# Two routed expert stages: one-hot gather and scatter products replaced by rows sorted through memory

## The chip, the cores and the metric

The kernel runs on one core of a Trainium2 chip: TensorE (PE), VectorE (DVE), ScalarE (ACT), GpSimd (POOL) and SyncE (SP), which here only issues transfers, and 16 DMA engines between the chip's memory and the on-chip buffers. The metric is the device time of one launch in microseconds (us), the median of several runs.

## The reference

A block of six stages on x of 8 x 64 rows (512 tokens) of 512 numbers, each added to x after a normalization: A cross attention over 1601 context rows, B an RWKV layer, C a mixture of experts, D a second cross attention, E a state space layer, F a second mixture of experts. Only C and F matter here.

```python
# C: 8 experts, 512 -> 1024 -> 512; the second choice sees the first one's output
residual = x; boost = x
for i in range(2):
    eo = selected_expert(boost, topk_idx[:, :, i])     # relu(x W1 + b1) W2 + b2
    outs.append(eo)
    if i == 0: boost = boost + 0.5 * eo
fused = sum(topk_vals[:, :, i] * outs[i])
return layer_norm(residual + fused, gamma, beta)
# F: 8 experts, 512 -> 2 x 512 -> 512, the two best of each token
hidden = silu(h[..., :D]) * h[..., D:]                 # h = x up_proj
out = einsum('ne,enh->nh', gate, hidden @ down_proj)
```

## The kernel before

Tokens lie as 4 tiles of 128 rows (`x`, `h_tok`). The router gives each token its choices as one-hot rows `c_oh`. An expert's tokens are put into tiles of 128 places, each tile of one expert. With 512 choices and 8 experts 11 tiles always suffice (`TILES_C`); C makes two rounds of 11, one for each choice, and F one round of 15 (`TILES_F`) for both choices. Unfilled places are computed too.

Routing: `ranks` (L659) counts on TensorE, by 14 small products, how many tokens of each expert come before each token; `places` on VectorE turns that into the list of each tile's expert (`c_te`, which SyncE reads to know which weights to load) and into each token's place `c_slot`. `places_everywhere` (L671) spreads the places over all partitions.

A tile: `gather` multiplies the tokens, split into two half-precision parts, with a 0/1 matrix that VectorE makes (L693, 32 matmuls), ScalarE copies the rows to `c_xg`; `products` (L705, 32 f32 matmuls) make the hidden layer; `down_halves` (24 half-precision matmuls, in the helper `group`, L413; C) or `down` (L732, 4 f32 matmuls; F) make the output rows; `scatter` (L713, 8 matmuls) adds them, as two parts again, through the transposed 0/1 matrix to four sums that stay in PSUM for the round. In C the sums start as the bias rows (L788), in F as x (L814). For C's down product ScalarE (L1259) and VectorE (L1969) split a tile's 128x4096 second weights into two parts `c_w2`, of which there is one buffer.

TensorE's order in a tile is products of j, gather of j+1, scatter of j-1, down of j. The first tile and the last two are written out, those between run in a loop of two tiles a turn (`pe.Fori`). Each tile ends with a drain that counts `slot_free`. SyncE loads a tile's weights in two parts (4096 columns, then the rest) into one of two slots of `wbuf`, each part as it comes free. After a round VectorE takes the four sums: half of them into `c_acc` (the second round's input), weighted into `c_res`. All engines run on their own and wait on semaphores; banks of PSUM go round in rings that the code numbers by `filled` and `emptied`.

Of the kernel before, what the change touches and what calls it, by code (L numbers as in the profile page):

```python
# [15 lines left out]
P = 128  # L16
# [98 lines left out]
def perceiver_kernel(nc, t, stages="ABCDEF"):  # L115

    with ExitStack() as ctx:
# [109 lines left out]

        def half(n, c=None):

            v = ar.take(n // 2).bitcast(F16)  # L230
            return v if c is None else v.rearrange("p (c n) -> p c n", c=c)

        c_acc, c_res = ar.take(NT * D, NT), ar.take(NT * D, NT)
        c_hid = ar.take(8 * P, 8)
        c_h1, c_h2, c_e, c_rows = (ar.take(4 * P, 4) for _ in range(4))
        c_xg = ar.take(C * P, C)
        c_hi, c_lo = half(NT * D, NT), half(NT * D, NT)
        c_ohi, c_olo = half(D), half(D)
        c_sel = half(NT * P, NT)
        c_selT = half(N)  # L240
        c_const = ar.take(3 * P + 17)
        c_iota, c_before, c_all = (c_const[:, P * j:P * (j + 1)] for j in range(3))
        c_j, c_p = c_const[:, 3 * P:3 * P + 16], c_const[:, 3 * P + 16:3 * P + 17]
        c_rk = ar.take((NT + 1) * EXPERTS, NT + 1)
        c_diag = ar.take(NT * P, NT)
        c_bc = ar.take(2 * N, 2)
# [3 lines left out]
        c_wcol = ar.take(2)  # L250
# [3 lines left out]
        c_ohT = ar.take(N)  # L254
        c_b2 = ar.take(D)
        c_w2 = hi_lo(ar.take(8 * D), 8)
        c_hid16 = hi_lo(ar.take(8 * P), 8)
        c_sum, c_w, c_nmx = stat(4), stat(8), stat(4)
        c_tl, c_tend, c_tst, c_place = stat(8), stat(8), stat(8), stat(1)
        c_slot = stat(8).rearrange("p (k t) -> p k t", k=2)  # L260

# [97 lines left out]
        diag_made, split_made = sem("diag_made"), sem("split_made")  # L359
        gather_made, out_split, scattered = sem("gather_made"), sem("out_split"), sem("scattered")  # L360
        shifted = sem("shifted")
        relu_made = sem("relu_made")
        w2_hi, w2_split, hid_hi, hid_split = sem("w2_hi"), sem("w2_split"), sem("hid_hi"), sem("hid_split")
        tiles_known, wcol_made, hid_made = sem("tiles_known"), sem("wcol_made"), sem("hid_made")
# [13 lines left out]
        def held(eng):  # L378
# [7 lines left out]
        SLOTS = ([("A", 0, 4), ("B", 1, 4), ("B", 2, 4), ("B", 3, 4)] + [("C", 4 + e, 2) for e in range(2 * TILES_C)]  # L386
                 + [("D", 26, 4), ("D", 27, 4), ("E", 28, 2)] + [("F", 29 + e, 2) for e in range(TILES_F)])
# [16 lines left out]
        def _(pe):  # L404
# [246 lines left out]
            def ranks(ring, chosen):  # L651

                bank = ring.claim(pe)
                for i in range(NT + 1):
                    parts = [(c_all, chosen[:, m, :]) for m in range(min(i, NT))]
                    if i < NT:
                        parts.append((c_before, chosen[:, i, :]))
                    for m, (a, b) in enumerate(parts):
                        mm = nc.tensor.matmul(ps[:, bank, EXPERTS * i:EXPERTS * (i + 1)], a, b, start=(m == 0),  # L659
                                              stop=(m == len(parts) - 1))  # L660
                ring.fill(mm)

            diags = [0]

            def places_everywhere(ring):

                diags[0] += 1
                pe.wait_ge(diag_made, diags[0])
                bank = ring.claim(pe)
                for i in range(NT):  # L670
                    mm = nc.tensor.matmul(ps[:, bank, P * i:P * (i + 1)], c_all, c_diag[:, i, :], start=True, stop=True)  # L671
                ring.fill(mm)

            tiles_done = [0]

            def tiles(n_tiles, first_slot, up, down_chunks, w2_at, start_sums, gate=False, ahead=None):

                g0 = fillsS.n
                t0 = tiles_done[0]
                banks = [(fillsV.n + i) % 4 for i in range(NT)]
                pe.wait_ge(ringV.emptied, fillsV.n)
                start_sums(banks)

                def gather(j):
                    pe.wait_ge(gather_made, j + (t0 + 1))
                    bank = ringS.claim(pe)
                    for c in range(C):  # L690
                        for i in range(NT):
# [6 lines left out]
                def products(j, k):  # L698

                    for half_of in range(2):  # L700
                        bank = ringS.claim(pe)
                        for f in range(4):
                            o = 4 * half_of + f
                            for c in range(C):
                                mm = nc.tensor.matmul(ps[:, bank, P * f:P * (f + 1)], up(k)[:, c, P * o:P * (o + 1)],  # L705
                                                      c_xg[:, c, :], start=(c == 0), stop=(c == C - 1))
                        ringS.fill(mm)

                def scatter(j, last=False):
                    pe.wait_ge(out_split, j + (t0 + 1))  # L710
# [55 lines left out]
                if ahead:  # L766
                    ahead[1]()
# [1711 lines left out]
```

## Time and profile before

| | us |
|---|---|
| median of 3 runs | 2523.11 (2520.73 to 2523.35) |
| profiled execution, its time | 2532.75 |
| profiled execution, its span | 2530.9 |
| TensorE busy | 2222.0 |
| VectorE / ScalarE / GpSimd busy | 1344.3 / 897.1 / 603.4 |

The span runs from the first to the last instruction of the profiled execution; its time holds a little more at both ends. A busy share is an average over stages with different limits. TensorE works in 88% of the span, but a stage's length is set by what ends last there, which the views by stretch and the chain of waits show.

### The profile page before, as it was taken

The page shows a single profiled execution, that of the slowest core. Times are in us where ns is not written, and L with a number is a line of the kernel's source. Part 1 is how long each engine was busy: PE and PEld are TensorE (multiplying, and loading weights), DVE is VectorE, ACT ScalarE, POOL GpSimd, SP SyncE. Part 2 cuts the span into 40 slices and gives each one's busy share as a digit, 9 for nine tenths or more (in the row PEclk, how much of TensorE's full clock was granted, in tenths as well). Part 3 has the DMA queues.
Part 4 walks back from the last instruction along what each step waited for, and adds up shares of the span by engine and source line. Part 5 has one row for each costly group of instructions (what it writes and reads, how often), then busy time and mean ns, then how long its engine had stood idle before and what let it go on. Part 6 is the DMA issues. An engine that isn't in the chain of part 4 may idle for free.

```text
span 2530.9 us, 32921 instructions
## 1 busy us (share of the span) xinstructions
PE 2222.0 (88%) x12908; PEld 1295.2 (51%) x12908; DVE 1344.3 (53%) x2735; ACT 897.1 (35%) x1529; POOL 603.4 (24%) x236
## 2 busy tenths in 40 slices
PE   7988989898898967797899799699998687778998
PEld 3545555454555543344677577443443233246776
DVE  4545455554545569533444445513415879964554
ACT  3544353454535334110454345310123443411222
POOL 3353361534436200000000000000001179930000
PEclk9999999999999979797899899899988579888999
DMA  5022020201201040100765466556820000005563
GB/s 200 1 79 66 14 79 1 79 22 58 79 1 56 1 166 0 67 0 12 280 244 199 189 247 258 221 207 228 305 107 7 0 0 0 1 15 203 218 215 117
DMA packets 65081, 268.48 MB, mean 106 GB/s; under 512 B 5264, under 2 KB 36240, under 8 KB 51520
## 3 DMA queue, kind: packets, MB, share of 16 engines
q1 hardware_dynamic: 64960, 266.81, 29.0%
q8 instruction: 82, 1.34, 0.2%
q14 instruction: 39, 0.32, 0.0%
HBM read 265.75 MB, written 1.05 MB: 105 GB/s over the span
## 4 chain that ended last, share of the span: by engine, by line
PE 65%; DVE 11%; issue 7%; ACT 7%; POOL 6%; DMA 3%; SPq 1%; POOLq 0%; ACTq 0%; DVEq 0%
PE ps L413 33%; PE ps L705 11%; ACT arena L1099 3%; PE ps L693 3%; PE ps L881 2%; PE ps L713 2%; PE ps L732 2%; DMA wbuf<-in_ctxT 2%; PE ps L491 2%; POOL arena L1463 2%; DVE arena L1590 2%; PE ps L844 2%; POOL arena L1474 2%; POOL arena L1422 2%; PE ps L519 1%
## 5 line engine op out<-in xcount | busy, mean ns | idle before, releaser
L413 PE MATMUL ps<-arena,wbuf 128*128 128x400 f16 (+2 forms) x1920 | 453.9, 390 | 18.0 <-issue 13.7
L413 PE MATMUL ps<-wbuf,arena 128*128 128x512 f16 (+2 forms) x1408 | 351.0, 406 | 5.2 <-DVE arena L1590 4.5
L413 PEld LDWEIGHTS ps<-arena,wbuf 128*128 128x128 f16 (+1 forms) x1920 | 218.5, 117 | 232.9 <-issue 130.1
L705 PE MATMUL ps<-arena,wbuf 128*128 128x128 f32 x2368 | 280.9, 281 | 20.3 <-issue 20.3
L705 PEld LDWEIGHTS ps<-arena,wbuf 128*128 128x128 f32 x2368 | 274.3, 196 | 41.6 <-issue 41.6
L1422 POOL TENSOR_TENSOR arena<-arena,cols 128x1601 f32<-128x1601 f32 x64 | 181.4, 2856 | 355.7 <-DVE small L1627 355.1
L1590 DVE SCALAR_TENSOR_TENSOR arena<-ps,arena 128x512 f16<-128x512 f32 (+2 forms) x236 | 140.2, 631 | 225.2 <-ACT arena L1052 225.2
L413 PEld LDWEIGHTS ps<-wbuf,arena 128*128 128x128 f16 (+2 forms) x1408 | 150.8, 110 | 191.9 <-issue 50.1
L1590 DVE SCALAR_TENSOR_TENSOR wbuf<-ps,wbuf 128x400 f16<-128x400 f32 (+3 forms) x256 | 137.9, 575 | 175.3 <-ACT wbuf L1052 174.5
L1052 ACT ACTIVATE wbuf<-ps 128x400 f16<-128x400 f32 (+3 forms) x256 | 120.9, 511 | 199.8 <-PE ps L413 198.0
L1029 ACT ACTIVATE arena<-ps 128x512 f32<-128x512 f32 (+1 forms) x116 | 74.8, 646 | 319.9 <-PE ps L413 104.3
L1052 ACT ACTIVATE arena<-ps 128x512 f16<-128x512 f32 (+2 forms) x236 | 117.8, 549 | 183.0 <-PE ps L413 182.9
L993 PE MATMUL ps<-arena,cols 128*128 128x512 f32 x256 | 132.7, 669 | 43.8 <-POOL arena L1474 35.2
L1463 POOL TENSOR_TENSOR arena<-arena,wbuf 128x1024 f32<-128x1024 f32 x64 | 148.9, 2359 | 66.3 <-DVE arena L2197 63.2
L503 PE MATMUL ps<-cols,arena 128*128 128x128 f32 (+1 forms) x832 | 117.6, 297 | 51.0 <-ACT arena L1099 50.4
L1491 POOL COPY arena<-arena 128x256 f32<-128x256 f32 x16 | 10.0, 658 | 619.2 <-DMA arena<-in_ctxT 554.9
L413 PE MATMUL ps<-arena 128*128 128x512 f16 (+3 forms) x592 | 148.8, 407 | 6.2 <-issue 5.5
L1620 DVE CUSTOM_DVE_ANT_0 arena<-ps,arena 128x400 f32<-128x400 f32 (+1 forms) x256 | 134.0, 568 | 11.5 <-PE ps L491 11.5
L503 PEld LDWEIGHTS ps<-cols,arena 128*128 128x128 f32 (+1 forms) x832 | 103.0, 154 | 71.9 <-ACT arena L1099 60.0
L1373 ACT ACTIVATE ps<-arena,small 128x512 f32<-128x512 f32 x128 | 83.1, 682 | 136.2 <-DVE arena L2223 117.7
L993 PEld LDWEIGHTS ps<-arena,cols 128*128 128x128 f32 x256 | 52.5, 213 | 123.1 <-issue 71.6
L1099 ACT ACTIVATE arena<-arena,small 128x1601 f32<-128x1601 f32 x64 | 103.9, 1624 | 30.3 <-DVE small L1627 30.3
(287 smaller groups left out, 3193.0 us busy)
## 6 DMA issues: line engine op xcount, KB each, us to landing
wbuf<-in_wC SPq DMA_DIRECT2D x22, 2052.0 KB, 7.3
wbuf<-in_wC SPq DMA_DIRECT2D x22, 2048.0 KB, 7.3
wbuf<-in_wF SPq DMA_DIRECT2D x15, 2048.0 KB, 7.6
wbuf<-in_ctx SPq DMA_DIRECT2D x48, 512.0 KB, 7.7
arena<-in_ctxT SPq DMA_DIRECT2D x24, 800.0 KB, 6.4
wbuf<-in_wF SPq DMA_DIRECT2D x15, 1024.0 KB, 4.9
wbuf<-in_wB SPq DMA_DIRECT2D x12, 1024.0 KB, 9.0
wbuf<-in_ctxT SPq DMA_DIRECT2D x14, 800.0 KB, 8.1
```

What stands on the lines that cost most here:

```text
L413: mm = nc.tensor.matmul(out(bank), a, b, start=(k == 0), stop=(k == len(pairs) - 1))
L503: mm = nc.tensor.transpose(ps[0:n, bank, P * j:P * (j + 1)], a_S[:, p % 2, P * kt:P * kt + n], ident)
L693: mm = nc.tensor.matmul(ps[:, bank, P * c:P * (c + 1)], rows_of[:, i, P * c:P * (c + 1)], c_sel[:, i, :], start=(i == 0 and m == 0), stop= ...
L705: mm = nc.tensor.matmul(ps[:, bank, P * f:P * (f + 1)], up(k)[:, c, P * o:P * (o + 1)], c_xg[:, c, :], start=(c == 0), stop=(c == C - 1))
L993: mm = nc.tensor.matmul(ps[:, Y_BANK, :], ident, e_hC[:, 2 * (j % 4) + n, :], start=(m == 0 and n == 0), stop=(m == STEPS - 1 and n == 1))
L1052: nc.scalar.activation(out, part(bank), ACT.Copy, scale=scale).then_inc(hi_made, 1)
L1099: nc.scalar.activation(a_S[:, p % 2, :], a_S[:, p % 2, :], ACT.Exp, bias=a_nm[:, p:p + 1], accum_out=a_rs[:, p:p + 1]).then_inc(probs_made, 1)
L1373: ins = nc.scalar.activation(ps[:, 2 * (j % 2) + n, :], e_de[:, c, :], ACT.Exp, scale=e_negA[:, a:a + 1])
L1422: nc.gpsimd.tensor_tensor(a_bias[:, p % 2, :], a_dist, col("slopes")[:, p:p + 1].broadcast_to([P, S2]), ALU.mult).then_inc(bias_made[p % 2 ...
L1463: nc.gpsimd.tensor_tensor(e_h[:, 2 * (j % 4):2 * (j % 4) + 2, :], dx, e_rows_of("B", j).rearrange("p (n k) -> p n k", n=2), ALU.mult).then ...
L1590: V.scalar_tensor_tensor(out=lo, in0=part(bank), scalar=scale, in1=hi, op0=ALU.mult, op1=ALU.subtract).then_inc(ring.emptied, 1)
L1620: ringV.empty(V.tensor_tensor_reduce(a_S[:, r, lo:hi], ps[:, bank, 0:hi - lo], a_bias[:, r, lo:hi], 1.0, -3e38, ALU.add, ALU.max, a_mx[:, ...
```

## The change

The places are now used as row numbers in memory. VectorE casts them to integers (`c_index`), GpSimd writes each token's row with an indirect transfer to its place in `moe_in`, a tensor in the chip's memory (`send`), one transfer for each 128 tokens: 4 in each round of C, 8 in F. ScalarE's queue loads all of a round's rows back in three transfers (tile 0, tiles 1 to 3, the rest) into `c_xt`, which holds the round. A tile's rows are then transposed on TensorE (4 transposes) in place of the gather. The output rows go to `moe_out` by a store on ScalarE's queue, and when the round's last store has landed GpSimd fetches each token's row with an indirect transfer into `c_back` (`fetch`), from which VectorE adds them. `moe_in` is filled once, at the start, with context rows by two transfers on SyncE's queue.

Around that: the ranks are counted in two products for all tiles, with running sums on VectorE (`ranked_rows`); both rounds of C are ranked at the start; the bias rows get banks of their own; the first parts `c_hid16` get a second buffer; the down product of a tile stands behind the products of the next; w2 is split after the output of the tile before; rounds are written out without loops; the weights' two parts have semaphores of their own.

TensorE:

```diff
+            def tiles(q0, n_tiles, down, early):
+                def rows_turned(q):
+                    j = place_of(q)
+                    if j in TILE_GROUPS:
+                        pe.wait_ge(tiles_in[TILE_GROUPS.index(j)], 16 * (min(q // TILES_C, 2) + 1))
                     bank = ringS.claim(pe)
                     for c in range(C):
-                        for i in range(NT):
-                            for m, rows_of in enumerate((c_hi, c_lo)):
-                                mm = nc.tensor.matmul(ps[:, bank, P * c:P * (c + 1)], rows_of[:, i, P * c:P * (c + 1)],
-                                                      c_sel[:, i, :], start=(i == 0 and m == 0),
-                                                      stop=(i == NT - 1 and m == 1))
+                        mm = nc.tensor.transpose(ps[:, bank, P * c:P * (c + 1)], c_xt[:, j, P * c:P * (c + 1)], ident)
...
-                def scatter(j, last=False):
...
+                for q in range(q0, end):
+                    if q + 1 < end:
+                        products(q + 1)
+                    if q + 2 < end:
+                        rows_turned(q + 2)
+                    down(q)
```

ScalarE (`first` is `w2_upper(0)` in C's first round, `after(q)` is `w2_upper(q + 1)` in C):

```diff
+                def rows_out(q):
+                    if q >= 2:
+                        act.wait_ge(tile_out[q % 2], 16 * (q // 2))
+                    from_bank(c_rows[:, q % 2, :], whole, ACT.Copy, scale=scale)
+                    act.wait_ge(ringS.emptied, takes.off + takes.n)
+                    j = place_of(q)
+                    act.dma_start(moe_out[P * j:P * (j + 1), :], c_rows[:, q % 2, :]).then_inc(tile_out[q % 2], 16)
+
+                act.wait_ge(rows_sent, 16 * NT * (min(q0 // TILES_C, 2) + (1 if q0 < 2 * TILES_C else 2)))
+                cuts = TILE_GROUPS + (n_tiles,)
+                for g in range(3):
+                    a, b = cuts[g:g + 2]
+                    act.dma_start(c_xt[:, a:b, :], moe_in[P * a:P * b, :].rearrange("(j p) d -> p j d", p=P)) \
+                        .then_inc(tiles_in[g], 16)
+                if first:
+                    first(q0)
+                rows_turned()
+                hidden(q0)
+                rows_turned()
+                end = q0 + n_tiles
+                for q in range(q0, end):
+                    if q + 1 < end:
+                        hidden(q + 1)
+                    if q + 2 < end:
+                        rows_turned()
+                    rows_out(q)
+                    after(q)
```

GpSimd in stage C, and the waits of SyncE's loads of the second weights there:

```diff
+                for i in range(NT):
+                    send(h_tok, i, i)
...
+                all_out(TILES_C - 1)
+                for i in range(NT):
+                    fetch(i, TILES_C)
+                pool.wait_ge(slots_made, 2)
+                for i in range(NT):
+                    pool.wait_ge(acc_made, i + 1)
+                    send(c_acc, i, NT + i)
+                all_out(2 * TILES_C - 1)
+                for i in range(NT):
+                    fetch(NT + i, TILES_C)
...
+                def down(q):
+                    if q >= 2:
+                        sp.wait_ge(w2_split, 2 * (q - 1))
+                        sp.wait_ge(ringS.emptied, fill_at["up", q - 2])
+                    down_load(q, t["wC"], q // TILES_C, SLOT)
```

On TensorE, in the middle of a round of C, before: one tile of the loop (L705 products, L693 gather, L713 scatter, L413 down product; the register rows belong to the loop).

```order
L741 ISA
L96 REGISTER_ALU
L705 MATMUL ps<-arena,wbuf 128x128 x16
L96 REGISTER_ALU
L705 MATMUL ps<-arena,wbuf 128x128 x16
L693 MATMUL ps<-arena 128x128 x32
L713 MATMUL ps<-arena 128x512 x8
L413 MATMUL ps<-arena 128x512 x24
```

The same engine in the changed kernel, the end of C's first round and the first tile of the second (L693 is now the products, L678 the transposes, L424 the down product):

```order
L678 MATMUL ps<-cols,arena 128x128 x4
L424 MATMUL ps<-arena 128x512 x24
L693 MATMUL ps<-arena,wbuf 128x128 x32
L424 MATMUL ps<-arena 128x512 x48
L678 MATMUL ps<-cols,arena 128x128 x4
L693 MATMUL ps<-arena,wbuf 128x128 x32
L678 MATMUL ps<-cols,arena 128x128 x4
```

The gather's 32 and the scatter's 8 matmuls are gone, 4 transposes stand in their place, and nothing of the loop is left; the down products of a round's last two tiles (the row of 48) follow each other with no products between.

On ScalarE, at the start of C's first round in the changed kernel, up to the first store (L1187 loads of a round's rows, L1212 the first part of w2, L979 copies out of PSUM, L1226 and L1233 the hidden layer, L1181 the store):

```order
L1187 DMA arena<-moe_in 128x512
L1187 DMA arena<-moe_in 128x3x512
L1187 DMA arena<-moe_in 128x7x512
L1212 ACTIVATE arena<-wbuf 128x2048 x2
L979 ACTIVATE arena<-ps 128x512
...
L979 ACTIVATE arena<-ps 128x512 x2
L1181 DMA moe_out<-arena 128x512
L1212 ACTIVATE arena<-wbuf 128x2048 x2
```

ScalarE issued no transfer before; the split of w2 stood ahead of a tile's hidden layer, and now stands behind the output of the tile before.

On GpSimd, in stage C of the changed kernel (L1462 `send`, L1484 the shift of x, which alone stood here before, L1467 `fetch`):

```order
L1462 DMA moe_in<-hn,arena 1920x512 x4
L1484 TENSOR_TENSOR x<-x,rows 128x512 x4
L1467 DMA arena<-moe_out,arena 128x512 x4
L1462 DMA moe_in<-arena 1920x512 x4
L1467 DMA arena<-moe_out,arena 128x512 x4
```

Sixteen indirect transfers stand now where there was none, the middle eight between the two rounds.

## Rows read from the trace of the kernel before

**Rows 1.** Page: the chain that ended last, shares of the span by engine.
```profile
PE 65%; DVE 11%; issue 7%; ACT 7%; POOL 6%; DMA 3%; SPq 1%; POOLq 0%; ACTq 0%; DVEq 0%
```

**Rows 2.** Stretches: length, busy us per engine, then granted clock, DMA share, GB/s.
```profile
24.00:57.00 33.00, 30.87 (x127) 14.27 (x126) 14.99 (x17) 13.84 (x20) 20.78 (x5) 0.95 0.35 106
1188.75:1217.57 28.82, 19.55 (x81) 14.07 (x81) 9.39 (x29) 0.70 (x2) 0.00 (x0) 0.50 0.61 247
1202.00:1217.57 15.57, 10.69 (x41) 5.85 (x41) 4.97 (x9) 0.70 (x2) 0.00 (x0) 0.50 1.00 425
1217.57:1409.33 191.76, 183.18 (x1400) 138.76 (x1400) 90.09 (x143) 94.48 (x164) 0.00 (x0) 0.97 0.60 226
1409.33:1432.33 23.00, 13.72 (x57) 7.53 (x57) 10.43 (x17) 2.38 (x5) 0.00 (x0) 0.66 0.45 183
1432.33:1616.31 183.98, 176.54 (x1368) 132.27 (x1368) 86.99 (x125) 93.68 (x162) 0.00 (x0) 0.99 0.61 229
1616.31:1624.20 7.89, 1.90 (x9) 0.70 (x8) 5.89 (x9) 2.37 (x3) 0.00 (x0) 1.00 0.87 336
2264.85:2301.31 36.46, 22.13 (x101) 17.35 (x101) 14.71 (x49) 0.60 (x1) 0.00 (x0) 0.55 0.42 173
2301.31:2520.73 219.42, 211.81 (x1640) 165.80 (x1640) 118.03 (x258) 52.69 (x88) 0.00 (x0) 1.00 0.51 187
2520.73:2526.62 5.89, 1.90 (x8) 0.70 (x8) 3.76 (x7) 1.26 (x2) 0.00 (x0) 1.00 0.00 0
```

**Rows 3.** Stretches: one tile of C, from products to products.
```profile
1252.54:1269.55 17.01, 16.14 (x128) 12.05 (x129) 8.07 (x12) 9.05 (x17) 0.00 (x0) 1.00 0.67 249
```

**Rows 4.** Timeline of TensorE: the same tile, and a down product of F.
```profile
1252.54 7.41 PE L705 MATMUL ps<-arena,wbuf 128*128 128x128 f32 x64 [0.45 <-issue]
1259.79 1.95 PE L693 MATMUL ps<-arena 128*128 128x128 f16 x32
1261.57 1.89 PE L713 MATMUL ps<-arena 128*128 128x512 f16 x8
1263.30 5.38 PE L413 MATMUL ps<-arena 128*128 128x512 f16 x24
...
2355.21 3.60 PE L732 MATMUL ps<-wbuf,arena 128*128 128x512 f32 x8
```

**Rows 5.** Groups by line: busy us, mean ns of one | idle before.
```profile
L503 PE MATMUL ps<-cols,arena 128*128 128x128 f32 (+1 forms) x832 | 117.6, 297 | 51.0 <-ACT arena L1099 50.4
L788 PE MATMUL ps<-arena 8*128 8x512 f32 x16 | 14.3, 1073 | 12.1 <-DVE arena L1887 12.1
L1233 ACT ACTIVATE arena<-ps 128x512 f16<-128x512 f32 x22 | 13.1, 597 | 139.4 <-PE ps L413 139.4
L1259 ACT ACTIVATE arena<-wbuf 128x2048 f16<-128x2048 f32 x44 | 81.6, 1910 | 0.0
L1969 DVE SCALAR_TENSOR_TENSOR arena<-wbuf,arena 128x2048 f16<-128x2048 f32 x44 | 98.9, 2289 | 9.1 <-ACT arena L1259 7.4
L1452 POOL TENSOR_TENSOR arena<-arena 128x512 f32<-128x512 f32 x8 | 10.1, 1268 | 132.8 <-ACT arena L1337 132.8
L1422 POOL TENSOR_TENSOR arena<-arena,cols 128x1601 f32<-128x1601 f32 x64 | 181.4, 2856 | 355.7 <-DVE small L1627 355.1
```

**Rows 6.** Transfers: issue ns min/median/max on SyncE, us to landing; the output's store.
```profile
L2255 SPq DMA_DIRECT2D wbuf<-in_wC x44: 332/338/1382, 1199.3 to 1584.1; - x44
DMA to landing us min/median/max: 7.1/7.3/22.1
...
out<-x SPq DMA_DIRECT2D x1, 1024.0 KB, 3.9
```

**Rows 7.** Timeline at the start of C: the tile list on VectorE, the first products.
```profile
1195.57 0.20 DVE L1851 COPY arena<-ps 128x40 f32<-128x40 f32 x1 [5.09 <-PE ps L659]
...
1198.17 0.17 DVE L1872 TENSOR_SCALAR arena<-arena 128x11 int32<-128x11 f32 x1
...
1217.57 9.61 PE L705 MATMUL ps<-arena,wbuf 128*128 128x128 f32 x64 [0.73 <-issue]
```

More of the change, by code:

```diff
@@ L249, in perceiver_kernel @@
         c_te = ar.take(2 * 16, 2)
-        c_wcol = ar.take(2)
+        c_index = ar.take(2 * NT).bitcast(U32)
         c_oh = ar.take(3 * NT * 8).rearrange("p (k t e) -> p k t e", k=3, t=NT)
@@ L653, in ranks @@
                 bank = ring.claim(pe)
[L654 to L660, printed above, removed]
@@ L661, in ranks @@
-                ring.fill(mm)
[L663 to L669, printed above, removed]
-                for i in range(NT):
[L671 to L688, printed above, removed]
+                for n, counted in enumerate((c_before, c_all)):
+                    at = NT * EXPERTS * n
+                    mm = nc.tensor.matmul(ps[:, bank, at:at + NT * EXPERTS], counted, flat(chosen), start=True, stop=True)
@@ L736, in step @@
-                def step(j, k, slot_count, first=False, last=False):
-                    pe.wait_ge(slot_in[k % 2], slot_count)
-                    if first:
-                        pe.wait_ge(ringS.emptied, g0 + 1)
-                    else:
-                        pe.wait_ge(ringS.emptied, j * 4 + (g0 + (2 if ahead and last else 0)))
-                    products(j, k)
-                    if not last:
-                        gather(j + 1)
-                    if not first:
-                        scatter(j - 1)
-                    if gate:
-                        pe.wait_ge(hid_made, j + 1)
-                        down(j, k)
-                    else:
-                        down_halves(j)
-                    pe.drain().then_inc(slot_free, 1)
@@ L1995, in stage_c @@
-                moments(c_res)
+                chosen(0)
+                chosen(1)
+                for i in range(NT):
+                    bank = ringV.take(dve)
+                    V.scalar_tensor_tensor(out=c_acc[:, i, :], in0=ps[:, bank, :], scalar=0.5, in1=h_tok[:, i, :],
+                                           op0=ALU.mult, op1=ALU.add)
+                    ringV.empty(V.scalar_tensor_tensor(out=c_res[:, i, :], in0=ps[:, bank, :], scalar=weight(0, i),
+                                                       in1=h_tok[:, i, :], op0=ALU.mult, op1=ALU.add))
@@ L1996, in stage_c @@
+                chain.wait()
+                for i in range(NT):
+                    dve.wait_ge(rows_back[NT + i], 16)
+                    link(V.scalar_tensor_tensor(out=c_res[:, i, :], in0=c_back[:, NT + i, :], scalar=weight(1, i),
+                                                in1=c_res[:, i, :], op0=ALU.mult, op1=ALU.add))
+                    chain.done(V.bn_stats(ln_st[:, 6 * i:6 * i + 6], c_res[:, i, :]))
+                moments(c_res, begun=True)
                 for i in range(NT):
```

524 lines of the change are left out of this document (247 added, 277 removed).

## The prediction

> **What bounds the kernel now.** I read the chain that ended last first: TensorE carries 65% of it [rows 1]. So I cut the three routed passes out with the view of busy time by stretch: for each pass from its first product to the end of its last down product, and the stretches around them [rows 2]. The reader is to see two kinds. In the passes TensorE is busy 183.18 of 191.76 us, 176.54 of 183.98 and 211.81 of 219.42, at the full granted clock almost throughout: TensorE is the limit, the DMA engines are at 0.51 to 0.61. In the five stretches between (28.82, 23.00, 7.89, 36.46 and 5.89 us) little or nothing runs beside the chain, so each link counts. One tile shows the make-up [rows 3, 4]: products for 7.25 us from start to start, gather 1.78, scatter 1.73, down products 5.38, and 0.87 of gap.
>
> **Inside the passes.** Gather and scatter go; four transposes come, which the profile has: 117.6 us of busy time over 832 transposes of the same 128x128 form is 0.14 each in the overlap, 0.18 where they follow each other, so 0.7 for four [rows 5]. The drain and the loop's branch between tiles go too. A tile of C becomes 7.25 + 0.7 + 5.38 = 13.35 us. In F, whose down product takes 3.60 [rows 4], it becomes 7.25 + 0.7 + 3.6 = 11.55.
>
> Does anything else need longer? In C one buffer holds the split w2, so from the end of a down product to the next there is a chain: ScalarE copies the rows out (0.60), issues their store (taken as 0.34, SyncE's price), splits the first half (1.91), VectorE the lower halves (2 x 2.29), and about 0.15 of hand-over: 7.6 us [rows 5, 6]. TensorE does products and transposes meanwhile, 7.95. So the chain is covered, by 0.4 us only. The last tile of a round has no products left to cover it: there the 7.6 us are bare, and the last down product starts after an idle array. After such a pause the granted clock was 0.50, and the first products took 9.61 instead of 7.41 [rows 2, 4, 7]; I give the last down product 7.3, between 5.38 and twice that.
>
> Round 1: first products 9.6, the bias rows of the second choice 3.6 (half of a pass's 14.3/2 us at half clock [rows 5]), transposes 0.7, nine tiles 120.1, then 7.25 + 5.4 + 7.6 + 7.3: 161.6, which is 30.2 less than 191.76. Round 2 without the bias rows: 158.0, 26.0 less. F: 9.6 + 0.7 + 13 x 11.55 + 7.25 + 2 x 3.6 = 174.9, 44.5 less. Sum: -100.7.
>
> **The links between.** Two prices are new. *p*: how long GpSimd takes to issue one indirect transfer of 128 rows. No row has one. From below it is a plain transfer of 128 rows on SyncE, 0.34; from above GpSimd's 2.86 on a wide row. I take 1.3, its operation on a tile of the same 128x512 shape (1.27) [rows 5, 6]. *L*: from issue to landing of 256 KB. The output's 1024 KB take 3.9 on an idle queue; at the 425 GB/s that the engines reach when full, 768 KB of that is 1.8, so L lies between 2.1 and 3.9; I take 2.5, since the parts are small and their rows short [rows 2, 6].
>
> Start of C (28.82 now): transposes and two count products 1.9, VectorE's copy, four running sums and the tile list 3.6 (2.8 of it as now [rows 7]), slots 0.7, four sends and landing 4p + L = 7.7: 14 us. ScalarE then issues three loads, and queued behind its wait stand the first w2 split (3.8) and the copy of the first rows, so the first product comes at about 21, if the sends are not held up. They share the DMA engines with the first four weight loads, of which the last landed after 22.1 us while the engines stood at 1.00 [rows 2, 6]; if these go first, it comes at 34. I take 28: -0.8.
>
> Round boundary (23.00 now): copy and store issue 0.9, L, four fetches 4p + L, sum 0.75, last send p + L, load L, transposes and copy at half clock 1.8: 13.4 + 5p = 19.9, -3.1. VectorE's c_res and w2_lower stand behind its wait for the rows, but the first needs of them come after two tiles' products.
>
> End of C (7.89 now): 0.9 + L + 4p + L + 1.4 for one row block's sum and statistics = 12.5, and 1.5 for stage D's weight loads in the way: 14.0, +6.1.
>
> Start of F (36.46 now): counts 0.9, VectorE 3.7, slots 0.7, eight sends 10.4, L, load L, transposes and copy 1.7: 22.4, or 26 behind the weight loads; I take 25, -11.5. The saving is that four broadcast products, four copies of them, the split and the residual's products are no longer there.
>
> End of F (5.89 now): 0.9 + L + 8p + L + 0.75 = 17.1, +11.2.
>
> The links sum to +1.9. The copy that fills moe_in at the start (3.9 MB) costs nothing: it lies behind stage A's first loads, in a stretch where the DMA engines are at 0.35 [rows 2]; without that cover it would be 9 us at 425 GB/s.
>
> **Sum.** -100.7 + 1.9 = -99 us. The profiled execution took 2532.75 us, so it would take 2434; the median of the runs shown is 2523.11, 9.6 lower, and what is measured against it should be near 2425. The p enters about 25 times where nothing hides it (5 + 4 + 8 + 8), L twelve times. p at 0.34 gives 24 less, at 2.86 39 more; L gives -5 to +17; the start of C -7 to +6; a tile price wrong by 0.3 us, 10 either way.
>
> **The rivals.**
> *GpSimd dear.* p near 2.9: the ends of C and F become 19 and 30 us, the boundary 28, and the time 2464. For it: GpSimd is slow in all rows shown. Against: the rows here are arithmetic on 512 to 1601 elements, an issue handles 128 addresses. 0.18.
> *GpSimd cheap.* p near 0.34: 2401. For it: SyncE issues the same number of rows in that. 0.13. The Trainium skill says this too: DMA: Bandwidth & Descriptors, section Anatomy of one DMA, puts dispatch at some 50 ns, calls descriptor generation small, and the constant 2.0 us on the completion. No run here shows a transfer from GpSimd; by its figures an estimate is about 2395.
> *Weights ahead of rows.* The sends wait for the weight loads at both starts: 6 + 1 us on top, 2432. The engines' 1.00 there [rows 2] speaks for it, and that no row tells how two queues share them against being sure: 0.15 within the forecast's own range. The same page, section Queues, rings and completion order, says that an engine alternates between queues by whole packets, which would set a few 2 KB rows behind rows of 16 KB; by it the first product of C comes near 34 us.
> *The split or the loads become the bound.* If ScalarE's store issue takes 1.38, the longest seen on SyncE, the w2 chain is 8.6 and C's tile 14.0: 13 us for some 20 tiles. A tile of C moves 249 GB/s x 17.01 us = 4.2 MB [rows 3], and 0.26 for its store; in 13.35 us that asks for 335 GB/s, and at 310 the tile would be 14.4: 20 us more. 2438 to 2445. For it: one stretch shows 336; against: another 425 [rows 2]. 0.10.
> *Slower than before.* One mechanism: GpSimd's issue on the five unhidden links. From p = 1.3 + 99/25 = 5.3 us on, the whole saving is given back, at the ends and the boundary; at 6 the time is 2542. Nothing near that is in the rows, but none excludes it. 0.05.
> *The change does less than it says.* Were the tile not bound by TensorE's own work but by something that the gather covered, tiles would stay near 16.7, and only the links move: 2525. PE's 16.14 busy of 17.01 us speaks against it [rows 3]. 0.02.
>
> **How the numbers follow.** The forecast with the weights case inside it has 0.52, and the likeliest time is 2425. Range: p cheap with a short L, 2392, to p dear with a longer L, 2478; the slower case and the dearest corner stay outside. A difference under 0.2% (5 us) is about what cannot be told from no change. Faster: all but the last two rivals, 0.93; same 0.02; slower 0.05.
>
> **What would show it.** Tiles of C start 13.3 to 13.5 us apart, of F 11.5 to 11.7, with no idle before the products; one pause of about 7.6 us before the last down product of each round; about 20 us from the last down product of round 1 to the first product of round 2; about 17 from the last down product to the output's issue. GpSimd's rows give p directly. The prediction is wrong if tiles are farther apart with a DMA or ScalarE as what ended the wait, or if p is beyond 3 us.

## The result and the profile after

The changed kernel takes 2435.6 us (median of 4 executions, 2433.26 to 2438.22), the kernel before 2522.55 (2520.73 to 2523.35): ratio 0.9657, 95% interval 0.964 to 0.9673, or 86.95 us less. The forecast was 2425, its range 2392 to 2478. The executions of before lie mostly near 2522 us (mean granted clock 0.926) and now and then near 2534 (0.920), and its profile is of the second kind, which matters only where rows of the two profiles are subtracted outside the routed stages.

TensorE's share of the chain that ended last hardly moved from [rows 1], while the waits on transfers and GpSimd came in:

```profile
PE 64%; issue 8%; DVE 8%; POOL 8%; ACT 7%; DMA 5%; SPq 1%; POOLq 0%; ACTq 0%; DVEq 0%
```

The stretches that answer to the eight of [rows 2] (start of C, round 1, boundary, round 2, end of C, start of F, F, end of F), in the view of busy time by stretch of the kernel after, columns as there:

```profile
1185.53:1219.26 33.73, 11.46 (x29) 5.75 (x29) 17.53 (x52) 4.31 (x3) 9.06 (x8) 0.50 0.79 318
1219.26:1384.13 164.87, 156.03 (x1016) 117.01 (x1016) 62.48 (x47) 85.98 (x150) 0.00 (x0) 0.92 0.79 307
1384.13:1404.02 19.89, 1.12 (x5) 0.75 (x5) 9.83 (x10) 4.90 (x4) 8.25 (x8) 0.61 0.55 174
1404.02:1561.78 157.76, 147.49 (x1008) 112.05 (x1008) 59.38 (x42) 85.86 (x150) 0.00 (x0) 0.95 0.80 313
1561.78:1576.48 14.70, 0.00 (x0) 0.00 (x0) 5.49 (x8) 1.88 (x2) 4.18 (x4) 0.65 0.53 183
2209.79:2243.06 33.27, 2.15 (x9) 1.65 (x9) 4.02 (x23) 0.60 (x1) 7.83 (x8) 0.50 0.74 287
2243.06:2411.86 168.80, 168.00 (x1136) 138.75 (x1136) 20.76 (x30) 41.82 (x74) 0.00 (x0) 0.98 0.75 281
2411.86:2429.22 17.36, 0.00 (x0) 0.00 (x0) 6.01 (x8) 0.60 (x1) 8.67 (x8) 0.62 0.48 136
```

| stretch | before | forecast | after | after minus forecast |
|---|---|---|---|---|
| start of C | 28.82 | 28 | 33.73 | +5.7 |
| round 1 | 191.76 | 161.6 | 164.87 | +3.3 |
| boundary | 23.00 | 19.9 | 19.89 | 0.0 |
| round 2 | 183.98 | 158.0 | 157.76 | -0.2 |
| end of C | 7.89 | 14.0 | 14.70 | +0.7 |
| start of F | 36.46 | 25 | 33.27 | +8.3 |
| F | 219.42 | 174.9 | 168.80 | -6.1 |
| end of F | 5.89 | 17.1 | 17.36 | +0.3 |
| sum | 697.2 | 598.5 | 610.4 | +11.9 |

So the routed stages give 86.8 us, which is about the measured difference of 86.95; the forecast wanted 98.7. The error is not spread: the two starts miss by 14.0, round 1 by 3.3, and F is 6.1 better. By the profiles alone the difference would be 97.0; the other 10 us lie in stages that the change leaves alone, and the first experiment looks at them.

A tile of C in the kernel after, on TensorE's timeline, answers to [rows 3, 4]; the last row is VectorE's lower half of the split w2 in the same tile:

```profile
1342.20 7.31 PE L693 MATMUL ps<-arena,wbuf 128*128 128x128 f32 x64
1349.34 0.60 PE L678 MATMUL ps<-cols,arena 128*128 128x128 f32 x4
1349.95 5.37 PE L424 MATMUL ps<-arena 128*128 128x512 f16 x24
1355.16 1.05 PE L693 MATMUL ps<-arena,wbuf 128*128 128x128 f32 x8
...
1345.40 4.49 DVE L1909 SCALAR_TENSOR_TENSOR arena<-wbuf,arena 128x2048 f16<-128x2048 f32 x2 [6.17 <-ACT arena L1212]
```

From products to products it is 12.96 us instead of 17.01. Gather, scatter and the gap gave 4.38 [rows 4], the other two products are 0.28 shorter, counted from one row's start to the next, and the transposes take 0.61 back. TensorE's rows show no idle time, but the down product starts at 1349.95, just when the split of w2 ends (1345.40 + 4.49 = 1349.89). The view of waits for TensorE's weight loads (PEld), over C's two rounds, says how often that is so (us in total, times, the longest):

```profile
PEld ps L424 <- DVE arena L1909: 21.3, 20, 8.1
```

Twenty of the 22 down products waited for the split, 21.3 us in all: most of that in the pauses at the ends of the two rounds, some 0.2 us in each of the others. The end of round 1, on VectorE and TensorE: the lower half of the split w2 and the last down product.

```profile
1371.32 4.49 DVE L1909 SCALAR_TENSOR_TENSOR arena<-wbuf,arena 128x2048 f16<-128x2048 f32 x2 [6.17 <-ACT arena L1212]
...
1375.88 8.25 PE L424 MATMUL ps<-arena 128*128 128x512 f16 x24 [7.59 <-DVE arena L1909]
```

The pause is 7.59 us, and the product behind it takes 8.25 instead of 5.37, at a mean granted clock of 0.64, so at the lower level (1.2 GHz) for most of it. At the start of C, in turn on GpSimd (first and last send of four), ScalarE and TensorE:

```profile
1192.33 1.19 POOL L1462 DMA_INDIRECT moe_in<-hn,arena  x1 [302.59 <-DVE arena L1881]
...
1196.42 0.96 POOL L1462 DMA_INDIRECT moe_in<-hn,arena  x1 [0.30 <-issue]
...
1211.79 1.36 ACTq L1187 DMA_DIRECT2D arena<-moe_in  x3
...
1219.26 10.00 PE L693 MATMUL ps<-arena,wbuf 128*128 128x128 f32 x64 [0.73 <-issue]
1229.19 4.87 PE L730 MATMUL ps<-arena 8*128 8x512 f32 x8
...
1235.84 10.23 PE L693 MATMUL ps<-arena,wbuf 128*128 128x128 f32 x64 [0.73 <-issue]
```

The last send is issued at 1197.38, but ScalarE, which waits for all four to land, issues its loads only at 1211.79, 14.4 us later. The queues of that stretch (1185 to 1225 us: packets, MB, share) and the landing times:

```profile
q1 hardware_dynamic: 576, 8.40, 51.6%
...
q0 software_dynamic: 320, 1.05, 6.5%
...
moe_in<-hn,arena POOLq DMA_INDIRECT x4, 12.1
```

1.05 MB of rows share the engines with 8.40 MB of weights, which SyncE issues at the same time. The fetches on the page, for p:

```profile
L1467 POOL DMA_INDIRECT arena<-moe_out,arena x16 | 16.9, 1057 | 547.6 <-DMA moe_out<-arena 543.6
```

### The profile page after: what moved, and what is told of

The parts are those of the page before. It is cut to its first block, busy times and chain, and to the rows that moved or that the text cites. A ratio compares the mean times of both kernels' runs of the same rounds, so it can differ in the third digit from the quotient of the medians.

```text
span 2433.5 us, 28850 instructions
## 1 busy us (share of the span) xinstructions
PE 2065.9 (85%) x11448; PEld 1190.5 (49%) x11448; DVE 1190.9 (49%) x2318; ACT 876.6 (36%) x1489; POOL 636.1 (26%) x268
## 4 chain that ended last, share of the span: by engine, by line
PE 64%; issue 8%; DVE 8%; POOL 8%; ACT 7%; DMA 5%; SPq 1%; POOLq 0%; ACTq 0%; DVEq 0%
PE ps L424 39%; PE ps L693 11%; ACT arena L1049 3%; PE ps L831 2%; POOL arena L1424 2%; POOL arena L1435 2%; PE ps L514 2%; DMA wbuf<-in_ctxT 2%; PE ps L502 2%; PE ps L794 2%; POOL arena L1383 2%; DVE arena L1595 1%; PE ps L530 1%; DVE wbuf L1595 1%; POOL arena L1389 1%
## 5 line engine op out<-in xcount | busy, mean ns | idle before, releaser
L424 PE MATMUL ps<-arena,wbuf 128*128 128x400 f16 (+2 forms) x1920 | 451.7, 389 | 17.2 <-issue 15.0
L424 PE MATMUL ps<-wbuf,arena 128*128 128x512 f16 (+2 forms) x1528 | 403.6, 420 | 5.2 <-DVE arena L1595 4.5
L424 PEld LDWEIGHTS ps<-arena,wbuf 128*128 128x128 f16 (+1 forms) x1920 | 217.6, 117 | 230.8 <-issue 127.1
L693 PEld LDWEIGHTS ps<-arena,wbuf 128*128 128x128 f32 x2368 | 280.3, 198 | 16.6 <-issue 13.9
L693 PE MATMUL ps<-arena,wbuf 128*128 128x128 f32 x2368 | 281.4, 281 | 5.8 <-issue 5.8
L424 PEld LDWEIGHTS ps<-wbuf,arena 128*128 128x128 f16 (+2 forms) x1528 | 171.8, 116 | 213.5 <-issue 71.4
L979 ACT ACTIVATE arena<-ps 128x512 f32<-128x512 f32 x150 | 93.8, 635 | 397.2 <-PE ps L424 238.6
L424 PE MATMUL ps<-arena 128*128 128x512 f16 (+3 forms) x592 | 154.6, 419 | 17.3 <-DVE arena L1909 16.1
L1909 DVE SCALAR_TENSOR_TENSOR arena<-wbuf,arena 128x2048 f16<-128x2048 f32 x44 | 98.9, 2289 | 136.8 <-ACT arena L1212 136.8
L1467 POOL DMA_INDIRECT arena<-moe_out,arena x16 | 16.9, 1057 | 547.6 <-DMA moe_out<-arena 543.6
## 6 DMA issues: line engine op xcount, KB each, us to landing
wbuf<-in_wC SPq DMA_DIRECT2D x22, 2048.0 KB, 11.8
```

What stands on the lines that cost most here:

```text
L424: mm = nc.tensor.matmul(out(bank), a, b, start=(k == 0), stop=(k == len(pairs) - 1))
L693: mm = nc.tensor.matmul(ps[:, bank, P * f:P * (f + 1)], up[:, c, P * o:P * (o + 1)], c_xg[:, c, :], start=(c == 0), stop=(c == C - 1))
L979: ringS.empty(nc.scalar.activation(out, part(bank), func, **kw))
L1909: V.scalar_tensor_tensor(out=flat(c_w2[1])[:, cut], in0=w[:, cut], scalar=W_UP, in1=flat(c_w2[0])[:, cut], op0=ALU.mult, op1=ALU.subtract) ...
```

## The experiments

**before_again.** The kernel before, unchanged, once more. 

> The kernel before, unchanged, profiled once more. Its first profiled execution took 2532.75 us and its other executions 2520.73 to 2523.35; in the profile of after the stretches that the change leaves alone took 10.6 us less than in that first profile (3.2 up to the first transposes of C, 7.3 between the end of C and the ranks of F). Theory: this is the excess of that one execution; a new profile takes about 2522 and these two stretches stand within 2 us of those of after (1185.5 us to the first transposes of C, 633.3 us between C and F). Rival: the change makes them shorter; then they are again 1188.75 and 640.65 us long.

It took 2533.51 us (one execution), and its stretches in stages D and E are those of the first profile to 0.02 us. The same stretches of before (first two rows) and of after:

```profile
1634.78:1912.48 277.70, 263.35 (x1048) 120.09 (x1049) 76.63 (x210) 43.88 (x86) 10.03 (x16) 0.94 0.58 205
1912.48:2252.51 340.03, 266.44 (x497) 107.96 (x497) 276.53 (x247) 132.90 (x208) 213.29 (x96) 0.81 0.00 1
```

```profile
1587.07:1860.01 272.94, 258.27 (x1048) 116.72 (x1048) 76.78 (x210) 43.88 (x86) 10.09 (x16) 0.96 0.59 208
1860.01:2195.87 335.86, 259.70 (x496) 105.41 (x497) 276.47 (x247) 132.90 (x208) 213.14 (x96) 0.83 0.01 2
```

The theory as put fell: the longer stretches are not an accident of one execution, and the rival's two lengths came again. The instructions are the same and the granted clock is lower (0.94 for 0.96, 0.81 for 0.83). But that the change shortens them for good, as the rival has it, is not shown either: in the other kernels of this study, all with the change, D takes 271.4 to 278.0 us and E 335.8 to 340.0. Only the medians without these 10 us agree with the sum of the routed stretches (86.95 and 86.8). Why both profiles of before come at the lower clock stays open.

**weights_behind_rows.**

```diff
                     up(q)
+                    if q == 0:
+                        sp.wait_ge(rows_sent, 16 * NT)
                     down(q)
```

and the same in F with the count of all its sends. 

> At both starts SyncE waits, after the first tile's up weights, until all sends have landed, before it issues the other three weight loads. Theory (the 8.2 MB of weights go ahead of the rows): the sends land some 2.5 us after their last issue, the first product of C comes 20 to 22 us after the first transposes of the chosen experts instead of 33.7, that of F 23 to 25 us after the ranks instead of 33.3, time 2413 us (2408 to 2420). Rival one (an indirect transfer needs its 13 to 14 us to land whatever else runs): both starts within 1 us of after, 2435 us. Rival two (the weights are late instead, and the second tile waits for them): the first products come early, but the time is 2425 to 2433 us.

2424.06 us (ratio to before 0.9604, 0.9572 to 0.9637), above the theory's range. The sends land early: ScalarE's loads are issued 5.6 us after the last send instead of 14.4, so rival one is out. F's first products came 23.6 us after the ranks, as the theory says (2209.58 to 2233.18). In C the rows were transposed at 20.2 us, 12 earlier than in the kernel after, yet the first products came at 31.7. ScalarE's timeline of this kernel shows why:

```profile
1204.63 1.37 ACTq L1187 DMA_DIRECT2D arena<-moe_in  x3
1214.59 3.71 ACT L1212 ACTIVATE arena<-wbuf 128x2048 f16<-128x2048 f32 x2 [28.16 <-DMA wbuf<-in_wC]
1218.20 0.58 ACT L979 ACTIVATE arena<-ps 128x512 f32<-128x512 f32 x1
```

The copy of the first rows (L979) stands in ScalarE's queue behind the split of w2 (L1212), and that waits for the down weights that are now held back. Both starts were set by the weights; in C a second wait stood right behind the first.

**copy_first.**

```diff
+                rows_turned()
                 if first:
                     first(q0)
-                rows_turned()
                 hidden(q0)
```

> As weights_behind_rows, and on ScalarE the copy of the first transposed rows stands ahead of the first split of w2. In weights_behind_rows C's rows were transposed 20.2 us after the first transposes of the chosen experts, but the first products came at 31.7, and ScalarE's copy ran only after the split, which waited for the held-back down weights. Theory (ScalarE's queue: the copy was held by the split ahead of it): the first products of C start 22 to 23 us after those transposes, and the time is 5 to 9 us under the 2424 of weights_behind_rows, 2415 to 2419 us, less than the whole 9 since the second tile's weights come late. Rival (the first tile's up weights themselves land only at 31 us): no change, 2424 us.

2413.54 us (0.9561, 0.9537 to 0.9585), 10.5 less than weights_behind_rows: the first products of C start 22.0 us after the chosen transposes (1188.39 to 1210.36), 11.8 earlier than in the kernel after. The theory holds; ScalarE's order is now:

```profile
1209.67 0.60 ACT L979 ACTIVATE arena<-ps 128x512 f32<-128x512 f32 x1 [22.06 <-PE ps L678]
1217.24 3.71 ACT L1212 ACTIVATE arena<-wbuf 128x2048 f16<-128x2048 f32 x2 [6.98 <-DMA wbuf<-in_wC]
```

**weights_in_pieces.** Does the order of issue hold the rows back, or the size of what the weights are cut into?

```diff
-                sp.dma_start(wbuf[:, k, 0:4096], weights[bass.ds(e, 1), :, 0:4096].rearrange("o p n -> (o p) n")) \
-                    .then_inc(up_in[k], 16)
+                for a in range(0, 4096, 1024):
+                    sp.dma_start(wbuf[:, k, a:a + 1024],
+                                 weights[bass.ds(e, 1), :, a:a + 1024].rearrange("o p n -> (o p) n")).then_inc(up_in[k], 16)
```

and the same for the down part. 

> Each weight load of C and F is issued as four transfers of a quarter of the columns, so that a weight row on a partition is 4 KB at a time and not 16 KB (8 KB or 4 KB in F's down part becomes 2 KB). The bytes, their order and the waits stay. Theory (a DMA engine alternates between queues by packets, so that each 2 KB row packet waits for one weight packet, whatever its size): C's loads of rows are issued some 4 us after the last send instead of 14, as the four sends then share with 2 to 4 MB of weights instead of 8.4, and the first products of C start 24 to 26 us after the first transposes instead of 33.7; F's start becomes 25 to 28 us; 2420 us (2414 to 2430). Rival (the weights go first because they are issued first, and 8 MB are 8 MB): both starts within 2 us of after, 2436 us or a little more for SyncE's additional issues.

2424.76 us (0.9623, 0.9608 to 0.9637). The queues (packets, MB, share) while rows and weights are both under way, in the kernel after (first two rows, 1198 to 1210 us) and in this one (1195 to 1200 us), and this kernel's landing times:

```profile
q1 hardware_dynamic: 287, 4.18, 81.9%
q0 software_dynamic: 287, 0.98, 19.9%
...
q1 hardware_dynamic: 296, 1.08, 54.8%
q0 software_dynamic: 285, 0.96, 47.3%
...
moe_in<-hn,arena POOLq DMA_INDIRECT x4, 7.7
```

In both kernels about one packet of weights goes for each packet of rows, and a weight packet is 3.7 KB on average instead of 14.6 (a packet of rows is 3.4 KB, more than one row of 2 KB). ScalarE's loads are issued 6.7 us after the last send instead of 14.4, and C's start is 26.8 us instead of 33.7. F's start shrank less, to 30.0. The rival, by bytes and order alone, is out; the sizes were forecast too well. The edit changes one thing more: SyncE needs until 1201.98 for its 16 issues, where the four of the kernel after end at 1195.61. That alone could let rows pass, but the counts of packets show the turns themselves. The Trainium skill, page DMA: Bandwidth & Descriptors, section Queues, rings and completion order, says that an engine goes round its queues packet by packet. The counts agree, and the delay behind the last send is 7.7 us less for a quarter of the packet.

**double_transfers.**

```diff
-                for i in range(NT):
-                    send(h_tok, i, i)
+                for out in (spare[0], moe_in):
+                    for i in range(NT):
+                        send(h_tok, i, i, out)
```

and likewise for F's sends and last fetches. 

> GpSimd issues every send of C's first round and of F twice (the first copy to a spare table, the second to moe_in) and every fetch at the end of F twice (the first copy to free space on chip): 4, 8 and 8 issues more. Theory (at the starts the weight loads, not the issues, set when the rows land): C's start within 1.5 us of 33.7, F's start 1 to 4 us longer, the end of F 8 x 1.3 = 10.4 us longer: 2447 to 2452 us. Rival (the issues are on the path at the starts too): 5.1 + 10.2 + 10.4 = 25.7 us longer, 2461 us. If GpSimd's issue runs beside the transfer before it, so that the links are set by transfers, the end of F grows by less than 5 us: 2440.

2459.33 us (0.974, 0.9709 to 0.9771), 23.7 more than after and near the rival's 2461. F's end, from first products to the output's issue, grew by 9.7 us, 1.2 for each of eight fetches. But the starts grew too, C's by 6.2 us (to 39.9) and F's by 4.5 (to 37.8), so the theory fell in its claim that additional issues hide behind the weights; for F the rival's 10.2 is too much as well. The landing rows of C's start say it:

```profile
spare<-hn,arena POOLq DMA_INDIRECT x4, 12.1
moe_in<-hn,arena POOLq DMA_INDIRECT x4, 18.5
```

The rows do not wait behind a block of weights of fixed length. They take turns with it (419 packets of rows beside 422 of weights from 1200 to 1218 us), and more rows need more turns: the second four land 18.5 us after their issue (median) where the first four need 12.1.

**two_w2.** Buffer 1 is the space of the fetched rows, empty during a pass; the split runs one tile earlier.

```diff
-        c_w2 = hi_lo(ar.take(8 * D), 8)
+        c_w2 = [hi_lo(ar.take(8 * D), 8), hi_lo(flat(c_back), 8)]
...
-                    if q + 1 < 2 * TILES_C:
+                    if place_of(q) + 2 < TILES_C:
+                        w2_upper(q + 2)
+                    elif q == TILES_C - 1:
                         w2_upper(q + 1)
```

> C's split w2 gets a second buffer (the space for fetched rows, which is empty during the passes), and the split of a tile's w2 runs one tile earlier. Theory (the single buffer makes the pause before the last down product of a round and cools TensorE for it): 7.6 and 0.45 us of waits and some 2.9 us of the cold last down product go in each round, 22 us in all: 2414 us (2409 to 2419), the last down product takes 5.4 us. Rival one (the down weights land too late to be split earlier, 11.8 us after issue): the pause shrinks by less than 4 us, 2427 to 2436. Rival two (the last down product is slow for another reason than the pause): the pause goes, the product still takes 8.2, 2420 us.

2421.5 us (0.9591, 0.9561 to 0.962). TensorE in one tile of round 1 (products to products), at the end of round 1 and at the start of round 2:

```profile
1290.73 7.31 PE L693 MATMUL ps<-arena,wbuf 128*128 128x128 f32 x64
...
1303.51 7.30 PE L693 MATMUL ps<-arena,wbuf 128*128 128x128 f32 x64
...
1361.73 10.54 PE L424 MATMUL ps<-arena 128*128 128x512 f16 x48
1391.61 1.12 PE L678 MATMUL ps<-cols,arena 128*128 128x128 f32 x4 [19.34 <-DMA arena<-moe_in]
1393.45 10.26 PE L693 MATMUL ps<-arena,wbuf 128*128 128x128 f32 x64 [0.73 <-issue]
```

The last two down products are one row of 48 matmuls in 10.54 us: no pause, and no slow product behind it. So the pause comes from the one buffer, and the slow product from the pause. The tiles show one thing more: they lie 12.78 us apart instead of 12.96, and no down product waits for the split any more, so in the kernel after the split set the pace of C's tiles, by 0.18 us each. The time is still above the theory's range, since some was lost again: the second tile's split stands ahead of the copy of its rows on ScalarE, and round 2's second products waited 6.57 us.

**bias_first.** The second choice's bias rows go ahead of the round, where TensorE waits anyway.

```diff
                 bias_rows(0)
+                bias_rows(1)
                 all_emptied(ringS)
-                tiles(0, TILES_C, down, lambda: bias_rows(1))
+                tiles(0, TILES_C, down, lambda: None)
```

> The bias rows of the second choice are made ahead of C's first round, where TensorE waits for the rows, instead of between the first and the second tile's products. Theory (the 4.8 us of bias rows and the pause at their end are what the first round took beyond the forecast, and they cool TensorE for the second products, 10.2 us instead of 7.4): round one becomes 7 to 8 us shorter, 2428 us (2426 to 2430). Rival (the second products are slow for the start alone): only the bias rows go, 2431 us.

2431.23 us (0.9638, 0.9613 to 0.9663; executions from 2427.91 to 2433.92). Round 1 with the boundary is 177.5 us instead of 184.8, 7.3 less, and the second products run warm:

```profile
1218.76 9.89 PE L693 MATMUL ps<-arena,wbuf 128*128 128x128 f32 x64 [0.73 <-issue]
...
1231.14 7.38 PE L693 MATMUL ps<-arena,wbuf 128*128 128x128 f32 x64 [2.05 <-issue]
```

The rows bear the theory out, 10.23 to 7.38 and the bias rows' own 4.87; the median shows 4.4 of it, no more than the rival's price, so the time alone does not decide.

**old_ranks.**

```diff
                 bank = ring.claim(pe)
+                for n in range(12):
+                    nc.tensor.matmul(ps[:, bank, 0:EXPERTS], c_all, chosen[:, n % NT, :], start=True, stop=True)
```

> The ranks are counted with as many products as before the change: twelve more 128x8 products go ahead of the two, for each of C's choices and for F. It apportions the third part of the change. Theory (a link is bare, so the products' time comes on top): 24 more instructions at 0.215 us are 5.1 us at each start, C's start 38.8 instead of 33.7 and F's 38.4 instead of 33.3, time 2446 us (2443 to 2448). Rival (something else, the transfers ahead of the first tile, ends last and hides the count): under 2 us at each start, 2436 to 2439 us.

2446.48 us (0.9692, 0.9667 to 0.9716), 10.9 more than after, with 5.2 of it at C's start (1186.47 to 1225.35, 38.9 us) and 5.0 at F's (2215.89 to 2254.17). The added products at the start of C:

```profile
1187.28 5.12 PE L666 MATMUL ps<-arena 128*128 128x8 f32 x24
```

Counting in two products is worth 10.9 of the change's 87 us: weights and sends both wait for the list, so nothing hides it.

**combined.** weights_behind_rows, copy_first, two_w2 with the second split behind the copy, and bias_first; in F the second tile's up weights go first among those held back. 

> All together: the weights behind the rows (in F the second tile's up weights first among those held back), the copy of the first rows ahead of the split, two buffers for the split w2 with the second tile's split behind the second copy, and the bias rows first. If the terms add up: 25 us for the second buffer (two_w2 gave 14, of which its own wait of 6.6 us and cold products of 2.8 in the second round took 9), 10.7 at F's start, 10 to 11 at C's start, 7 to 8 for the bias rows: 2436 - 54 = 2382 us (2376 to 2392). If they share the same waits (the weights become the limit of the first tiles when everything is earlier): 2392 to 2405 us.

2387.96 us (0.9465, 0.9445 to 0.9485), the fastest kernel of the study, 47.6 less than after. C's start is 21.9 us, F's 23.7, and round 1 150.4 (1207.76 to 1358.18). One new wait stands in the chain that ended last:

```profile
1203.54 17.61 DMA arena<-moe_in
...
1222.59 10.26 PE ps L693 x64
```

The second tile's rows come with those of the next two tiles, 768 KB on ScalarE's queue beside three weight loads, and need 17.6 us.

**combined_two.** `TILE_GROUPS = (0, 2, 5)` for `(0, 1, 4)`. 

> As combined, but the first load of a round's rows brings two tiles instead of one. In combined the second tile's rows (768 KB with those of the next two tiles) landed 17.6 us after their issue, beside three weight loads, and TensorE waited 4.2 us for them and ran the second products cold, 10.3 us. Theory: this wait goes, and with it the cold products, the first products come 0.6 us later in all three passes: 6 us less, 2382 us. Rival (the second tile's up weights are as late): 2387 us.

2393.88 us (0.9494, 0.9481 to 0.9507), 5.9 more than combined and above both forecasts. The rival is right about the wait, not about the time: the second products still start at 1222.41, now behind the up weights (15.28 us from issue to landing in the chain). Both starts grew by 1.1 us for the larger first load; the rest of the loss is not explained.

**combined_warm.**

```diff
+            def warm(n):
+                for _ in range(n):
+                    nc.tensor.matmul(ps[:, 0, :], ident, cols[:, 0:512], start=True, stop=True)
...
+                warm(18)
                 tiles(TILES_C, TILES_C, down, lambda: None)
```

> As combined_two, and TensorE multiplies constants (results that nobody reads) while it waits for rows: 18 products at the boundary of the rounds, 20 behind F's ranks. Theory (the first products take 9.9 us instead of 7.4 for the idle array before them): the granted clock stays up at the boundary, and the first products of round 2 take 7.4 us, as those of F if the clock rises early enough; 3 to 5 us less than combined_two. Rival (the constant products end after the rows are there, or keep a bank or a port busy): no gain, or some us lost at F's start, where they begin at the lower clock.

2394.22 us (0.9492, 0.9479 to 0.9504), no different from combined_two. The boundary on TensorE:

```profile
1354.93 15.61 PE L672 MATMUL ps<-cols 128*128 128x512 f32 x36
1377.58 1.11 PE L682 MATMUL ps<-cols,arena 128*128 128x128 f32 x4 [7.04 <-DMA arena<-moe_in]
1379.43 9.91 PE L697 MATMUL ps<-arena,wbuf 128*128 128x128 f32 x64 [0.73 <-issue]
```

The products end 7.04 us before the rows are there. Over them the granted clock is 1.00, over the pause and the transposes 0.62, and the first products take 9.91 us, where combined_two has 9.59. In F 3.8 us lie between the last constant product and the first products, the transposes among them, and those take 9.91 us as well (combined_two: 9.24). Whether products up to the last microsecond would help was not tried.

## Why the prediction was right, and by how much it was off, step by step

*TensorE bounds the passes.* Right for F, whose tiles lie 11.02 us apart, and nearly so for C with 12.96. The terms were too large: four transposes were put at 0.7, and the down products with their rows' whole durations, where the next work starts some 0.2 us before a row's end. By starts, the transposes are 0.44 us, C's down product 5.21 and F's 3.44. In F 13 tiles at 0.53 us less, and a first tile 1.0 longer, make the 6.1 us. In C the products, transposes and down product come to 12.78; the other 0.18 is the next step's.

*The split of w2 is covered by 0.4 us, bare for the last tile.* The chain and the bare end are right: a pause of 7.59 us for the 7.6 worked out, in both rounds, and 0.45 before the product ahead of it. The cover is not: products and transposes take 7.58 us by starts, not 7.95, so the chain of 7.6 is bare in nearly every tile of C, by 0.18 us. In kind this is the rival in which the split becomes the bound, which was priced at 0.6 us a tile; the tile came out cheap all the same, as all its terms were smaller. two_w2 shows the one buffer as the cause of both. The slow product behind the pause was put at 7.3 us and took 8.25.

*Round 1.* Mis-sized by 3.3 us. The bias rows were given 3.6 us and took 4.87; not foreseen is that they and the pause cool TensorE for the second products (10.23 us), which bias_first shows. The cheaper tiles hid a part.

*p = 1.3, L = 2.5.* p was right: most issues start 1.27 us apart, an issue of 0.94 to 1.2 and a gap of 0.30 (1.5 apart for the last fetches of F). L was an average that held: 2.0 us for a store (4.0 beside stage D's weights), 2.8 for a send or a load at the boundary, 3.5 to 3.7 for fetches. So the links with few weights or none in flight came out at 19.89 for 19.9, 14.70 for 14.0 and 17.36 for 17.1. The rivals of a cheap and a dear GpSimd, and the one that ends slower, are out. For the cheap one, the Trainium skill's page DMA: Bandwidth & Descriptors, section Anatomy of one DMA, had given 50 ns of dispatch and a small descriptor generation; the trace of after differs, with 1.06 us for a fetch on average, and decides.

*The starts.* This step failed: the terms for both starts were too small by 14.0 us together. I put the first product of C at 28 us as a middle between 21 and 34, and F's at 25 with 26 as the end behind the weights. They came at 33.7 and 33.3: the rival "weights ahead of rows" took place in full at C, and its price for F (1 us) was far too low. weights_behind_rows brings F's to 23.6 and copy_first C's to 22.0, near the free ends 22.4 and 21; weights_in_pieces shows that the size of the weights' packets has a large part in it. "Weights ahead" was not quite the mechanism: the rows take turns with the weights, packet for packet. That is also why F's price was too low: in the kernel after, from 2224 to 2236 us, 371 packets of rows went beside 377 of weights, and F's eight sends (640 packets) have more packets than the four weight loads there (576), so that the rows were through only after the last weights.

*The copy that fills moe_in costs nothing.* Nothing in the traces speaks against it: ScalarE's first instruction starts 0.34 us later than before, and stage C's transposes start at 1173.17 for 1173.83. It was not tried apart.

*The sum.* The likeliest time was 10.6 us too low, and it is that close only by luck: F's tiles, priced too dear by 6.1 us, stand against the starts (14.0) and round 1 (3.3). The 9.6 us taken off as the excess of one execution were right in amount, since the measured difference is that of the routed stretches, but before_again does not bear out the reason. The difference of the two profiled times, 97.0 us, is near the forecast 99 by accident.

## What to carry to other kernels

Before small rows are put in flight beside bulk loads, ask which packets they alternate with: holding three weight loads back until the rows had landed, with the copy that they feed ahead in its queue, gave 22 us at two starts. A chain that is "just covered" by a neighbour's work is bare wherever that neighbour is missing, at the end of each round, and a second buffer in space that is idle at that time removes it. Several repairs here exposed the next wait at the same place, so read the row that ended the wait again after each one. And "no idle time" on an engine does not prove that it is the limit: C's tiles waited 0.18 us each for the split, which only the end of the split beside the start of the down product, and the run with two buffers, show.

## What the runs showed of the hardware that I had not expected

GpSimd's indirect transfers of 128 rows of 2 KB go out every 1.27 to 1.5 us; it is their landing that varies, from 2.8 us with no weights in flight (1396.50 to 1399.27 at the boundary) to 15.3 beside weight loads (C's last send), where one packet of weights, 14.6 KB on average, goes for each packet of rows. The first products behind a pause take 8.8 to 10.3 us instead of 7.4 in these kernels, and 9.91 where TensorE had worked at 1.00 right up to a pause of 7.0 us.
